# Two TensorE fillers of 384 and 256 columns in a recommendation kernel (embedding gathers, pairwise products, top layer)

## The chip, the cores and the metric

The kernel runs on 8 cores of one Trainium2 chip. The batch of 2048 samples is split into 256 samples a core; the cores do not talk to each other. The metric is the device time of the slowest core in microseconds (us), median of several runs. Engines: PE is TensorE (PEld its weight loads), DVE is VectorE, ACT is ScalarE, POOL is GpSimd, SP is SyncE.

## The reference

Each sample has 13 dense features and 26 indices. The dense ones go through a small network, each index picks a row of 64 numbers from its table, and the products of every two of the 26 rows, with the network's 64 outputs, go through a top layer of 256 outputs:

```python
x = jax.nn.relu(dense_features @ W0 + b0)
x = jax.nn.relu(x @ W1 + b1)
dense_out = jax.nn.relu(x @ W2 + b2)
emb = jax.vmap(lambda t, idx: t[idx], in_axes=(0, 1), out_axes=1)(tables, sparse_features)
gram = jnp.einsum('bid,bjd->bij', emb, emb)
interact = gram[:, TRIU_I, TRIU_J]
features = jnp.concatenate([dense_out, interact], axis=1)
return features @ Wt + bt
```

All of it is fp32.

## The kernel before, in words

A core's 256 samples are worked through in eight stages of 32 samples (two halves of 16, u = 0 and 1). The rows of the tables are fetched by indirect DMAs that GpSimd issues (line 340), 52 in all, each for 128 rows, with a memset of a scratch tile between two of them (line 339). Each pair of gathers (u = 0 and 1) fills a tile that TensorE transposes (line 438) into PSUM; VectorE copies the turned rows to the tile `embT` (lines 263 to 287). TensorE then multiplies these rows by each other ("products": line 455 for the first seven stages, line 463 for the last one), VectorE and ScalarE pick the products out of PSUM into `feat` (line 303, half of the samples each as a rule), and after every four stages TensorE runs the top layer over `feat` (line 482), VectorE copies the result (line 384) and SyncE stores it (line 318). The last stage is cut into three batches of rows (n = 7, 8 and 9 in the steps below, `LAST` is 7) and two pieces of products (n = 7 and 8), so that little is left to do behind the last gather.

The order of TensorE's work is a list, written out by hand in `pe_steps` (lines 115 to 135). A step is ("T", batch, i) for a transpose, ("G", piece, 0, QUADS) for products, ("W", group, t0, t1) for a part of the top layer, and ("F", n) for a filler. A filler (lines 487 to 489) is a matmul of the identity with 512 columns of the network's weights into a PSUM tile that nobody reads any more; its result is not used. It waits for nothing and nothing waits for it, except that TensorE takes its instructions in order. fp32 matmuls run as two passes each, which the profile counts as two instructions; the transposes run as one.

The end of the list, which the change touches, is: transposes ("T", 7, 0), products of stage 6, one filler, transposes ("T", 8, 0), one filler, products ("G", 7), transposes ("T", 9, 0) of the last gathered rows, one filler, products ("G", 8), and the two parts of the top layer for the second group of stages.

What the steps wait for: transposes for their gather (line 437); products for VectorE's copy of the turned rows (line 448) and, from n = 2 on, for ScalarE's evacuation of the piece before the last (lines 449 and 450); the first part of the top layer (tiles 0 to 4) for the evacuations of the piece before the last, the second part (tiles 5 and 6) for those of the last piece (lines 478 to 480). VectorE's list at the end (lines 153 to 155) is: copy of batch 7, half an evacuation of stage 6, copy of batch 8, the other half, half an evacuation of piece 7, copy of batch 9 (the last rows), the other half of piece 7, the evacuation of piece 8, the copy of the result.

Of the kernel before, what the change touches and what calls it, by code (L numbers as in the profile page):

```python
# [44 lines left out]
QUADS = S // QUAD  # L45
# [3 lines left out]
TILES = (FIELDS + LEAD) // QUAD  # L49
# [29 lines left out]
LAST_T = TILES - CHUNK // QUAD  # L79
# [35 lines left out]
def pe_steps():  # L115


    steps = [("M", 0), ("M", 1), ("M", 2)]
    for b in range(LAST):
        takes = [("T", b, i) for i in range(len(BATCHES[b]))]  # L120
        if b > 0:
            takes.insert(2, ("G", b - 1, 0, QUADS))
        steps += takes


    half = TILES // 2 + 1
    for step, at in [(("W", 0, 0, half), ("T", 5, 2)), (("W", 0, half, TILES), ("T", 6, 0)), (("F", 1), ("G", 5, 0, QUADS)),
                     (("F", 2), ("T", 6, 2))]:
        steps.insert(steps.index(at) + 1, step)


    n, group = LAST, len(TOPS) - 1
    steps += [("T", n, 0), ("G", n - 1, 0, QUADS), ("F", 1), ("T", n + 1, 0), ("F", 1), ("G", n, 0, QUADS),
              ("T", n + 2, 0), ("F", 1), ("G", n + 1, 0, QUADS), ("W", group, 0, LAST_T), ("W", group, LAST_T, TILES)]
    return steps


PE_STEPS = pe_steps()


# [36 lines left out]
def build_program():  # L177
    nc = bass.Bass("TRN2", target_bir_lowering=False)
# [11 lines left out]
    with ctx:  # L190
        def sb(name, shape, dt=FP32):
            return ctx.enter_context(nc.sbuf_tensor(name, shape, dt))

        def pb(name, shape, dt=FP32):
            return ctx.enter_context(nc.psum_tensor(name, shape, dt))
# [18 lines left out]
        ident = sb("ident_sb", [P, P])  # L214
        xw0 = sb("xw0_sb", [DENSE, B + H0])
        mlp = sb("mlp_sb", [P, N_MLP])
# [13 lines left out]
        out_ps = [pb(f"out_ps_{i}", [P, 512]) for i in range(2)]  # L230
# [178 lines left out]
        def _(pe):  # L409
# [74 lines left out]
                if t1 == TILES:  # L484
                    last.then_inc(top_in_psum, 1)

            def fill(n):
                for _ in range(n):
                    nc.tensor.matmul(out_ps[1][:, :], ident[:, :], mlp[:, 0:512], start=True, stop=True)  # L489


            for step, *at in PE_STEPS:
                if step == "M":
                    [layer_0, layer_1, layer_2][at[0]]()
                    if at[0] == 0:
                        pe.wait_ge(ident_in, 16)
                        pe.wait_ge(mlp_in, 16)
                elif step == "T":
                    transposes(*at)
                elif step == "G":  # L500
                    products(*at)
                elif step == "W":
                    top(*at)
                else:
                    fill(*at)
                if step == "M" and at[0] == 2:


                    pe.wait_ge(dense_ready, 1)
                    pe.wait_ge(consts_set, 1)  # L510
                    pe.wait_ge(zeros_set, 1)
# [41 lines left out]
```

## Time and profile before

| what | us |
|---|---|
| median of 3 runs | 94.25 |
| the runs | 94.24 to 94.38 |
| the profiled execution, its own time | 94.16 |
| its span on the slowest core (core 7) | 92.6 |
| spans of the eight cores | 91.9 to 92.6 |

The profile is one execution on its slowest core. Busy times over the span: TensorE 49.8 us (54%), its weight loads 35.3 us, VectorE 42.7 us, ScalarE 22.5 us, GpSimd 70.0 us (76%). A row of a timeline gives start and duration in us, engine, line of the kernel, operation, what is written and read, shapes, the count of instructions merged, and in brackets how long the engine was idle before and what ended that. A matmul's recorded end is modelled and lies behind the moment at which the next pass can start, so the spacing of starts says how long a pass holds the engine. The granted clock of TensorE is given as a share of 2.4 GHz: 1.00 is the upper level, 0.50 is 1.2 GHz.

### The profile page before, as it was taken

How to read it: one execution, taken by the hardware profiler on the slowest of the kernel's cores; microseconds unless marked ns; L12 is line 12 of the kernel's file. 1: busy time of each engine (PE TensorE's matmuls, PEld its weight loads, DVE VectorE, ACT ScalarE, POOL GpSimd, SP SyncE). 2: the span in 40 equal slices, each digit the busy share in tenths (PEclk: the TensorE clock that was granted, in tenths of full speed). 3: DMA queues.
4: the chain of work that ended last, by engine and by line, in shares of the span. 5: the costliest groups of instructions: out<-in, count | busy, mean ns of one | idle time of the engine just before them, and what ended most of it. 6: DMA issues, size and time to landing. Idle time of an engine off the chain costs nothing.

```text
span 92.6 us, 833 instructions; the slowest of 8 cores (91.9 to 92.6 us)
## 1 busy us (share of the span) xinstructions
PE 49.8 (54%) x182; PEld 35.3 (38%) x182; DVE 42.7 (46%) x105; ACT 22.5 (24%) x88; POOL 70.0 (76%) x104
## 2 busy tenths in 40 slices
PE   0059199531651193129311941108997795976980
PEld 0046188220630190019001900007684731643960
DVE  3366930019339406910592002990198037576721
ACT  0003800320043007000700061000350087257410
POOL 2357779898988889898989898989898989870000
PEclk9999999999755555555795555555569999999999
DMA  0989411010101010101010101010101210100001
GB/s 7 111 241 249 158 54 28 14 28 14 28 14 28 14 28 18 28 14 28 14 32 14 28 18 28 14 28 21 28 14 28 71 28 14 28 14 14 0 0 57
DMA packets 2590, 3.71 MB, mean 40 GB/s; under 512 B 1085, under 2 KB 1469, under 8 KB 2586
## 3 DMA queue, kind: packets, MB, share of 16 engines
q0 software_dynamic: 1696, 1.74, 9.9%
q1 hardware_dynamic: 602, 1.27, 4.9%
q10 hardware_dynamic: 288, 0.66, 3.7%
q14 instruction: 3, 0.02, 0.1%
q8 instruction: 1, 0.02, 0.1%
HBM read 3.41 MB, written 0.26 MB: 40 GB/s over the span
## 4 chain that ended last, share of the span: by engine, by line
POOL 61%; issue 12%; DMA 11%; PE 10%; POOLq 1%; DVE 1%; DVEq 0%
POOL emb L340 44%; POOL spacer L339 17%; DMA emb<-tables,row_idx 8%; PE out_ps L482 3%; DMA idx_sb<-idx 3%; PE gram_ps L455 3%; PE rowsT_ps L438 2%; POOLq L190 1%; PE gram_ps L463 1%; PE out_ps L489 1%; DVE out_sb L384 0%; DVE row_idx L362 0%; DVE table_no L357 0%; DVE clamped L359 0%; POOL spacer L331 0%
## 5 line engine op out<-in xcount | busy, mean ns | idle before, releaser
L340 POOL DMA_INDIRECT emb<-tables,row_idx x52 | 49.4, 950 | 9.7 <-issue 9.4
L303 ACT COPY feat<-gram_ps 32x48 f32<-32x48 f32 (+2 forms) x80 | 18.4, 229 | 50.9 <-PE gram_ps L455 47.3
L438 PE MATMUL rowsT_ps<-ident_sb,emb 128*128 128x128 f32 x26 | 8.9, 369 | 30.5 <-DMA emb<-tables,row_idx 29.4
L286 DVE COPY wideT<-rowsT_ps 64x384 f32<-64x384 f32 x14 | 11.3, 805 | 21.1 <-PE rowsT_ps L438 20.9
L339 POOL MEMSET spacer<- 128x384 f32 x44 | 19.2, 435 | 0.0
L438 PEld LDWEIGHTS rowsT_ps<-ident_sb,emb 128*128 128x128 f32 x26 | 4.2, 162 | 38.2 <-issue 38.2
L455 PE MATMUL gram_ps<-wideT,embT 128*128 128x200 f32 x56 | 17.6, 482 | 0.9 <-DVE embT L287 0.9
L303 DVE COPY feat<-gram_ps 32x48 f32<-32x48 f32 (+2 forms) x64 | 14.4, 225 | 2.8 <-PE gram_ps L463 1.0
L455 PEld LDWEIGHTS gram_ps<-wideT,embT 128*128 128x128 f32 x56 | 14.7, 280 | 1.6 <-issue 1.4
L267 DVE COPY embT<-rowsT_ps 128x128 f32<-128x128 f32 x2 | 0.7, 374 | 16.2 <-PE rowsT_ps L438 16.2
L287 DVE COPY embT<-rowsT_ps 128x384 f32<-128x384 f32 (+2 forms) x10 | 7.2, 725 | 1.6 <-PE rowsT_ps L438 1.5
L482 PE MATMUL out_ps<-w_top_sb,feat 128*128 128x256 f32 x28 | 7.8, 431 | 0.0
L414 PE MATMUL out_ps<-xw_sb 13*128 13x256 f32 x8 | 3.7, 646 | 5.7 <-DMA xw_sb<-xw 5.7
L482 PEld LDWEIGHTS out_ps<-w_top_sb,feat 128*128 128x128 f32 x28 | 5.9, 220 | 1.1 <-issue 0.2
L423 PE MATMUL out_ps<-h,mlp_sb 128*128 128x256 f32 x16 | 5.1, 489 | 1.9 <-ACT h L392 1.9
L489 PE MATMUL out_ps<-mlp_sb,ident_sb 128*128 128x512 f32 x12 | 6.0, 593 | 0.0
L423 PEld LDWEIGHTS out_ps<-h,mlp_sb 128*128 128x128 f32 x16 | 4.0, 257 | 3.3 <-issue 2.6
L414 PEld LDWEIGHTS out_ps<-xw_sb 13*128 13x128 f32 x8 | 2.5, 325 | 6.3 <-issue 5.7
L392 ACT ACTIVATE h<-out_ps,mlp_sb 128x256 f32<-128x256 f32 x6 | 2.4, 474 | 5.4 <-PE out_ps L423 5.4
L366 DVE MEMSET wideT<- 64x3584 f32 x1 | 3.0, 3045 | 0.8 <-issue 0.8
L367 DVE MEMSET wideT<- 64x3584 f32 x1 | 3.0, 3045 | 0.8 <-issue 0.8
L392 ACT ACT_TABLE_LOAD x1 | 1.3, 1283 | 8.4 <-DMA mlp_sb<-mlp 8.4
(23 smaller groups left out, 14.3 us busy)
## 6 DMA issues: line engine op xcount, KB each, us to landing
w_top_sb<-w_top SPq DMA_DIRECT2D x1, 896.0 KB, 10.4
emb<-tables,row_idx POOLq DMA_INDIRECT x52, 2.5
mlp_sb<-mlp ACTq DMA_DIRECT2D x1, 579.5 KB, 6.7
out<-out_sb SPq DMA_DIRECT2D x2, 128.0 KB, 1.8
ident_sb<-ident ACTq DMA_DIRECT2D x1, 64.0 KB, 3.0
idx_sb<-idx SPq DMA_DIRECT2D x1, 52.0 KB, 2.8
xw_sb<-xw SPq DMA_DIRECT2D x1, 39.0 KB
unread<-tables,first_row POOLq DMA_INDIRECT x1, 9.8
```

Of the source, the lines that this page charges most:

```text
L286: copy(wideT[half, u, st, :, f0:f0 + nf].rearrange("p s x -> p x s"), turned[half, :, :])
L287: return copy(dst, turned.unsqueeze(1).broadcast_to(dst.shape))
L303: last = copy(dst[FP * g:FP * (g + 1), t:t1, :, :, s], gram[FP * s:FP * (s + 1), :, :, src:src + QUAD * (t1 - t - 1) + 1:QUAD].rearrange(" ...
L339: nc.gpsimd.memset(spacer[:, U * r + u, :], 0.0)
L340: nc.gpsimd.indirect_dma_start(emb[:, r, u, :], None, tables_d[:, :], bass.IndirectOffsetOnAxis(ap=row_idx[:, U * r + u:U * r + u + 1], ax ...
L392: return nc.scalar.activation(out, in_, ACT.Relu, bias=bias[0:out.shape[0], col:col + 1])
L414: last = nc.tensor.matmul(out_ps[c // 2][:, c % 2 * B:(c % 2 + 1) * B], xw0[:, B + c * P:B + (c + 1) * P], xw0[:, 0:B], start=True, stop=True)
L423: last = nc.tensor.matmul(out_ps[0][:, m * B:(m + 1) * B], w1[:, c, m * P:(m + 1) * P], h0[:, c, :], start=(c == 0), stop=(c == H0 // P - 1))
L438: last = nc.tensor.transpose(rowsT_ps[b % 2][:, i * P:(i + 1) * P], emb[:, r, :, :].rearrange("p u e -> p (u e)"), ident[:, :])
L455: last = nc.tensor.matmul(gram_ps[:, n % 2, a * U * P:a * U * P + U * w], quad.rearrange("p s f -> p (s f)"), wideT[:, :, slot, a * QUAD:( ...
L482: last = nc.tensor.matmul(out_ps[0][0:m, 0:OUT], feat[:, t, b0:b0 + m], w_top[:, t, :], start=(t == 0), stop=(t == TILES - 1))
L489: nc.tensor.matmul(out_ps[1][:, :], ident[:, :], mlp[:, 0:512], start=True, stop=True)
```

## The change

The argument of an "F" step is no longer a count of fillers but the number of columns of one filler. The first four fillers (one behind the products of stage 5, two behind ("T", 6, 2), one behind the products of stage 6) keep 512 columns; the count of two becomes two steps. The filler behind ("T", 8, 0) gets 384 columns, and the one behind ("T", 9, 0) gets 256.

```diff
     half = TILES // 2 + 1
-    for step, at in [(("W", 0, 0, half), ("T", 5, 2)), (("W", 0, half, TILES), ("T", 6, 0)), (("F", 1), ("G", 5, 0, QUADS)),
-                     (("F", 2), ("T", 6, 2))]:
+    for step, at in [(("W", 0, 0, half), ("T", 5, 2)), (("W", 0, half, TILES), ("T", 6, 0)), (("F", 512), ("G", 5, 0, QUADS)),
+                     (("F", 512), ("T", 6, 2)), (("F", 512), ("T", 6, 2))]:
         steps.insert(steps.index(at) + 1, step)
...
     n, group = LAST, len(TOPS) - 1
-    steps += [("T", n, 0), ("G", n - 1, 0, QUADS), ("F", 1), ("T", n + 1, 0), ("F", 1), ("G", n, 0, QUADS),
-              ("T", n + 2, 0), ("F", 1), ("G", n + 1, 0, QUADS), ("W", group, 0, LAST_T), ("W", group, LAST_T, TILES)]
+    steps += [("T", n, 0), ("G", n - 1, 0, QUADS), ("F", 512), ("T", n + 1, 0), ("F", 384), ("G", n, 0, QUADS),
+              ("T", n + 2, 0), ("F", 256), ("G", n + 1, 0, QUADS), ("W", group, 0, LAST_T), ("W", group, LAST_T, TILES)]
     return steps
...
-            def fill(n):
-                for _ in range(n):
-                    nc.tensor.matmul(out_ps[1][:, :], ident[:, :], mlp[:, 0:512], start=True, stop=True)
+            def fill(columns):
+                nc.tensor.matmul(out_ps[1][:, 0:columns], ident[:, :], mlp[:, 0:columns], start=True, stop=True)
```

## Rows read from the trace of the kernel before

**Rows 1.** The page's first line: the span and its spread over the cores
```profile
span 92.6 us, 833 instructions; the slowest of 8 cores (91.9 to 92.6 us)
```

**Rows 2.** The chain that ended last, from 81.9 us: start, us, what
```profile
82.05 2.42 DMA emb<-tables,row_idx
...
84.59 0.30 PE rowsT_ps L438
84.89 0.86 PE out_ps L489 x2
85.76 1.01 PE gram_ps L463 x16
86.77 3.23 PE out_ps L482 x14
```

**Rows 3.** The page, 40 slices of 2.3 us: TensorE's granted clock in tenths
```profile
PEclk9999999999755555555795555555569999999999
```

**Rows 4.** Timeline of TensorE's matmuls, from 78.3 us to the end
```profile
78.39 0.30 PE L438 MATMUL rowsT_ps<-ident_sb,emb 128*128 128x128 f32 x1 [1.15 <-DMA emb<-tables,row_idx]
78.62 1.59 PE L455 MATMUL gram_ps<-wideT,embT 128*128 128x200 f32 x8
...
81.47 0.30 PE L438 MATMUL rowsT_ps<-ident_sb,emb 128*128 128x128 f32 x1 [0.40 <-DMA emb<-tables,row_idx]
81.61 1.02 PE L489 MATMUL out_ps<-mlp_sb,ident_sb 128*128 128x512 f32 x2
82.74 1.11 PE L463 MATMUL gram_ps<-embT 64*128 64x68 f32 x16
...
84.73 1.02 PE L489 MATMUL out_ps<-mlp_sb,ident_sb 128*128 128x512 f32 x2
85.69 1.08 PE L463 MATMUL gram_ps<-embT 64*128 64x32 f32 x16
86.70 3.29 PE L482 MATMUL out_ps<-w_top_sb,feat 128*128 128x256 f32 x14
```

**Rows 5.** The same timeline in narrow windows, so that single passes show
```profile
85.16 0.59 PE L489 MATMUL out_ps<-mlp_sb,ident_sb 128*128 128x512 f32 x1
...
88.53 1.46 PE L482 MATMUL out_ps<-w_top_sb,feat 128*128 128x256 f32 x6
...
88.96 1.03 PE L482 MATMUL out_ps<-w_top_sb,feat 128*128 128x256 f32 x4
```

**Rows 6.** Timeline of VectorE around the last two batches
```profile
81.88 0.61 DVE L287 COPY embT<-rowsT_ps 128x256 f32<-128x256 f32 x1 [0.57 <-PE rowsT_ps L438]
...
85.00 0.38 DVE L287 COPY embT<-rowsT_ps 128x128 f32<-128x128 f32 x1 [0.17 <-PE rowsT_ps L438]
85.41 0.89 DVE L303 COPY feat<-gram_ps 32x32 f32<-32x32 f32 x4
86.88 1.53 DVE L303 COPY feat<-gram_ps 32x16 f32<-32x16 f32 x8 [0.59 <-PE gram_ps L463]
```

**Rows 7.** Timeline of TensorE's weight loads for the last products but one
```profile
82.71 1.00 PEld L463 LDWEIGHTS gram_ps<-embT 64*128 64x128 f32 x16 [0.91 <-issue]
```

**Rows 8.** Timeline of VectorE and TensorE at the first products (n = 0)
```profile
23.05 0.81 DVE L287 COPY embT<-rowsT_ps 128x384 f32<-128x384 f32 x1
...
24.00 0.41 PE L455 MATMUL gram_ps<-wideT,embT 128*128 128x200 f32 x1 [0.88 <-DVE embT L287]
```

**Rows 9.** Timeline of TensorE: products of stage 5 at the lower clock
```profile
63.25 3.01 PE L455 MATMUL gram_ps<-wideT,embT 128*128 128x200 f32 x8
```

**Rows 10.** Busy time by stretch: window, length, engines (instructions), granted clock, DMA, GB/s; 70:90: core 0
```profile
17.00:24.00 7.00, 2.15 (x10) 1.28 (x11) 3.38 (x6) 0.88 (x3) 6.32 (x9) 1.00 0.10 23
24.00:25.00 1.00, 1.00 (x4) 1.00 (x5) 0.00 (x0) 0.00 (x0) 0.83 (x3) 0.74 0.09 18
...
78.00:90.00 12.00, 10.35 (x63) 7.06 (x63) 6.67 (x28) 5.32 (x26) 4.50 (x7) 1.00 0.05 11
...
70.00:90.00 20.00, 15.61 (x82) 9.68 (x80) 10.77 (x37) 8.86 (x40) 11.37 (x17) 1.00 0.09 21
```

## The prediction

> **What bounds the kernel now.** I read the spans of the cores first. The slowest has a span of 92.6 us and the fastest of 91.9 us [rows 1], so no single core is ill, and any effect that is alike on all cores shows in full in the time. The profiled execution took 94.16 us, 0.09 us under the median of 94.25 us, and some 1.5 us of it lie outside the span. I make the sum as a difference and take it from the median.
>
> The second view is the chain of waits [rows 2]. Up to 82.05 us it is GpSimd issuing gathers one behind the other; the change has no instruction there. Then the last gather's transfer takes 2.42 us, and from 84.59 us on the chain is TensorE alone: the last transposes, the last filler with 0.86 us, 16 passes of products with 1.01 us, 14 passes of the top layer with 3.23 us, and then VectorE's copy of the result. So the filler of step ("T", n + 2, 0) is on the path that sets the end, by this view. The question is how much of its 0.86 us is really there, since the products behind it wait for something else as well: VectorE's copy of the transposed rows. The filler before it, behind ("T", n + 1, 0), is not in the chain.
>
> The third view is the clock in slices [rows 3]: the granted clock is at the upper of its levels, 2.4 GHz, from before 70 us to the end. All durations below are for that level.
>
> **The change part by part.** *New notation.* Four fillers keep 512 columns as they were; ("F", 2) becomes two steps of 512 at the same place. The passes come in the same order and number, without a wait, a semaphore or a DMA more. I cost it at nothing, without any need of cover.
>
> *What a filler costs.* One filler is two passes. The last one starts at 84.73 us [rows 4] and its second pass at 85.16 us [rows 5], so a pass of 512 columns holds TensorE 0.43 us and the filler feeds until 84.73 + 2 x 0.43 = 85.59 us. For 256 columns I take the top layer's passes: six of them from 88.53 us on take 1.46 us, four of them from 88.96 us on 1.03 us [rows 5], so two passes take 0.43 us, one 0.215 us. That is half, so columns set the cost. For 384 columns I interpolate 0.32 us a pass. The Trainium skill (TensorE: Matmul & The Clock Gate, "Back-to-back issue gap") gives about N/2.4 + 2.5 ns for a pass at the upper level, 0.216 us for 512 columns. By that figure the last filler would be over at 85.16 us, before the copy that the products also wait for, and the change would gain nothing: 94.25 us. The rows show twice the figure for this fp32 filler, so the measurement decides.
>
> *The last filler, 512 to 256.* It feeds until 84.73 + 2 x 0.215 = 85.16 us, 0.43 us earlier. The products need VectorE's copy too, which starts at 85.00 us and ends at 85.38 us [rows 6]. Today their first matmul starts at 85.69 us [rows 4], 0.31 us behind that copy and 0.10 us behind the end of the filler's feeding. What they would take behind the copy alone is to be read from the step before, where the same products stand behind the same two waits (lines 448 to 450): copy from 81.88 to 82.49 us [rows 6], filler fed until 81.61 + 0.86 = 82.47 us [rows 4], weight load at 82.71 us, matmul at 82.74 us [rows 4, 7]. There the matmul comes 0.27 us behind the filler's feeding, not 0.10, so the filler is not what it waited for; it was the copy, and the price from the end of the copy to the first matmul is 0.25 us. So the last products can start at 85.38 + 0.25 = 85.63 us instead of 85.69: a gain of **0.06 us**. The other 0.37 us of the filler's shortening turn into a pause in which TensorE waits for VectorE.
>
> The bounds: at the most, the price behind the copy is 0.14 us, as at the first products, whose copy ends at 23.05 + 0.81 = 23.86 us with the first matmul at 24.00 us [rows 8]; that would be a gain of 0.31 - 0.14 = 0.17 us. Those products have one semaphore wait fewer (n is 0, line 449), which is why I stay with the nearer row. At the least, the gain is nothing, or a loss of 0.03 us: the group of 16 passes behind a pause took 1.11 us, the one right behind a filler 1.08 us [rows 4].
>
> *What is late next.* The top layer starts at 86.70 us behind the products [rows 4]. Its first part waits also for VectorE's evacuation of the piece before, which ends at 85.41 + 0.89 = 86.30 us [rows 6]. With the 0.22 us from that copy's end at 82.49 us to the weight load at 82.71 us, the top layer could start at 86.52 us, so 0.18 us of gain pass through before this becomes the bound. The second part of the top layer starts at 88.96 us [rows 5] and waits for evacuations that end at 86.88 + 1.53 = 88.41 us [rows 6]; these start behind the products, move with them, and have 0.55 us of room. The copy of the result and the store behind it move along.
>
> *The filler before it, 512 to 384.* It feeds until 81.61 + 2 x 0.32 = 82.25 us instead of 82.47. The products behind it start at 82.71 us because of the copy that ends at 82.49 us, as shown. So nothing moves: the cover is that copy. If it were gone, up to 0.22 us could be gained on these products, but they are not in the chain, since the last transposes wait for the gather that lands at 82.05 + 2.42 = 84.47 us [rows 2].
>
> The sum: 0 + 0.06 + 0 = 0.06 us of gain, 94.25 - 0.06 = **94.19 us**. Against the profiled execution that is 94.10 us. A measurement of this kernel can tell about 0.2%, 0.19 us, from no change, so this forecast is "same".
>
> **The rivals.**
>
> *No gain (94.25 us).* The products' start is set by the copy alone already, or the top layer's start by the evacuation that ends at 86.30 us. For it: that end is only 0.40 us ahead of the top layer's start. Against it: the matmul at 85.69 us stands 0.31 us behind its copy, the one at 82.74 us only 0.25 us [rows 4, 6]. The page's figure for a pass leads to this case too.
>
> *More gain (94.08 us).* Behind a shorter filler the products follow the copy in 0.14 us, as at 24.00 us [rows 8]. Against it: the products at 82.71 us, with the same waits, did not.
>
> *The clock falls (97.1 us), slower.* The fillers compute nothing that is used; what they leave behind is a busy TensorE. With less of it, the granted clock could fall to 1.2 GHz about 86 us, just ahead of the top layer. The price: eight passes of products took 3.01 us at the lower level and 1.59 us at the upper one [rows 4, 9], a factor of 1.89; the top layer's 3.29 us [rows 4] become 6.2, and the time 94.2 + 2.9 = 97.1 us. It decides if one core alone falls, as the slowest sets the time. For it: the clock did fall on this core at about 24.5 us, after a stretch of 7 us in which TensorE was busy for 2.15 [rows 10]. The Trainium skill (TensorE: Matmul & The Clock Gate, "HAM oscillation — how this bites in real kernels") has pauses between bursts, in which TensorE waits for a transfer, bring back the lower level; by it, a change that lengthens pauses is a risk, and the fall at 24.5 us agrees with it. Against it here: from 78 to 90 us TensorE is busy for 10.35 of 12 us, and the clock stays up on all eight cores over 70 to 90 us (rows like core 0's for each) [rows 10]. The change takes 0.22 + 0.43 us from these, and what is left, some 9.7 of 12 us, is a far denser stretch than the one ahead of the fall. Its new pauses are 82.25 to 82.71 and 85.16 to 85.63 us, under 0.5 us, where the pause of 1.15 us before 78.39 us [rows 4] cost no clock.
>
> **How the numbers follow.** The forecast gets 0.62, no gain 0.17, more gain 0.10, the falling clock 0.08; 0.03 is left for a shift of either sign that I do not see. The range takes in the first three: from the largest gain against the profiled execution, 94.16 - 0.17 = 93.99, to the highest run shown, 94.38, with the loss of 0.03 us, 94.41; rounded outwards, 93.98 to 94.42 us. The falling clock is left out. Faster by over 0.2% means below 94.06 us: the edge of the third case and half of the rest, 0.05. Slower means above 94.44 us: the clock, and the other half of the rest, 0.09. Same: 0.86.
>
> **What would show it.** In the changed kernel's profile the last filler's second pass should start 0.21 to 0.22 us behind its first, the last products 0.25 us behind the end of VectorE's copy, and the top layer 1.01 us behind them, as now. The products behind the 384 filler should start 1.27 us behind their transposes (81.47 to 82.74 us), as now. The chain should have VectorE's copy in the place of the last filler. The forecast is wrong if the clock shows less than 1.00 on any core between 80 and 90 us, if the last products start more than 0.1 us sooner behind their transposes, or if the top layer no longer follows the products.

## The result, and the profile after

The changed kernel takes 96.91 us, median of 4 executions (95.79 to 97.56), against 94.25 us for the kernel before beside it (94.09 to 94.38). The ratio is 1.023, with a 95% interval of 1.012 to 1.034: slower, though this first measurement leaves open whether by more than 2%. A second one, the last of the experiments, gives 1.026 (1.022 to 1.031). These intervals leave out executions in which one die as a whole looks slower than the other; what happens here hits single cores on both dies, so below I give all executions and count cores.

The list of cores of the profiled execution (97.02 us) shows where to look. Its columns are the span and the mean granted clock:

```profile
core 0: 92.0 us, clock 0.777
core 1: 94.0 us, clock 0.762
core 2: 93.8 us, clock 0.764
core 3: 91.8 us, clock 0.777
core 4: 94.0 us, clock 0.764
core 5: 95.5 us, clock 0.768
core 6: 92.2 us, clock 0.778
core 7: 94.2 us, clock 0.746
```

Three cores (0, 3 and 6) are as fast as any core before [rows 1]; five are at 93.8 to 95.5 us, and the slowest sets the time. Core 3 and core 5 ran the same program, so the page of core 5, with its granted clock in 40 slices of 2.4 us, tells what differs:

```profile
PEclk9999999999955555555555795555899999975589
```

In the last five slices (7, 5, 5, 8, 9) the clock leaves its upper level and comes back, where before it stayed up [rows 3]. The busy times by stretch of core 5 say it in numbers (window, length, TensorE, its weight loads, VectorE, ScalarE, GpSimd, granted clock, DMA share, GB/s):

```profile
84.00:85.00 1.00, 0.28 (x2) 0.31 (x3) 0.83 (x4) 0.95 (x5) 0.00 (x0) 0.79 0.03 10
85.00:91.00 6.00, 6.00 (x27) 4.66 (x27) 2.64 (x13) 2.16 (x12) 0.00 (x0) 0.50 0.00 0
91.00:92.00 1.00, 1.00 (x5) 0.86 (x4) 0.00 (x0) 0.00 (x0) 0.00 (x0) 0.80 0.00 0
```

The clock falls between 84 and 85 us (a mean of 0.79 over that stretch), stays at 1.2 GHz for all of 85 to 91 us, and returns in the stretch after, with the top layer still running. The timeline of TensorE on core 5 has the price:

```profile
84.72 0.45 PE L438 MATMUL rowsT_ps<-ident_sb,emb 128*128 128x128 f32 x1 [0.82 <-DMA emb<-tables,row_idx]
84.96 1.06 PE L488 MATMUL out_ps<-mlp_sb,ident_sb 128*128 128x256 f32 x2
85.95 1.92 PE L463 MATMUL gram_ps<-embT 64*128 64x32 f32 x16
87.80 5.05 PE L482 MATMUL out_ps<-w_top_sb,feat 128*128 128x256 f32 x14
```

The last products take 1.92 us and the top layer 5.05, against 1.08 and 3.29 [rows 4]: 0.84 + 1.76 = 2.6 us more on the path. That is most of the 2.9 us by which this span of 95.5 us is longer than the longest before. The rest is two times 0.13 us: the transposes start later here (84.72 against 84.59 us), and the filler, slowed as well, holds the products back (1.23 us from the transposes to the products, against 1.10 before). On core 1 the clock fell later, and only the top layer paid, by the same view:

```profile
86.39 4.97 PE L482 MATMUL out_ps<-w_top_sb,feat 128*128 128x256 f32 x14
```

Cores 2, 4 and 7 are like core 1 (4.95 to 4.98 us). On core 3, where the clock stayed up, the end of the chain of waits (start, us, what) shows the step that the prediction worked out:

```profile
84.22 0.38 DVE embT L287
84.61 0.25 issue
84.86 1.08 PE gram_ps L463 x16
85.94 3.23 PE out_ps L482 x14
```

VectorE's copy stands where the last filler stood [rows 2]. The last products start 0.26 us behind its end (84.22 + 0.38 = 84.60), against 0.31 us before. So the gain was there, 0.05 us, and where the clock fell it was lost many times over.

### The profile page after: what moved, and what is told of

The parts are those of the page before. It is cut to its first block, busy times and chain, and to the rows that moved or that the text cites. A ratio compares the mean times of both kernels' runs of the same rounds, so it can differ in the third digit from the quotient of the medians.

```text
span 95.5 us, 833 instructions; the slowest of 8 cores (91.8 to 95.5 us)
## 1 busy us (share of the span) xinstructions
PE 52.8 (55%) x182; PEld 38.3 (40%) x182; DVE 42.8 (45%) x105; ACT 22.5 (24%) x88; POOL 70.0 (73%) x104
## 3 DMA queue, kind: packets, MB, share of 16 engines
q1 hardware_dynamic: 602, 1.27, 4.5%
## 4 chain that ended last, share of the span: by engine, by line
POOL 68%; issue 13%; PE 9%; DMA 6%; POOLq 1%; DVE 1%; DVEq 0%
POOL emb L340 49%; POOL spacer L339 19%; PE out_ps L482 5%; DMA idx_sb<-idx 3%; DMA emb<-tables,row_idx 3%; PE gram_ps L463 2%; POOLq L190 1%; PE out_ps L488 1%; PE rowsT_ps L438 0%; DVE out_sb L384 0%; DVE row_idx L362 0%; DVE table_no L357 0%; DVE clamped L359 0%; POOL spacer L331 0%; DVEq L383 0%
## 5 line engine op out<-in xcount | busy, mean ns | idle before, releaser
L455 PE MATMUL gram_ps<-wideT,embT 128*128 128x200 f32 x56 | 18.2, 494 | 7.9 <-issue 5.4
L482 PE MATMUL out_ps<-w_top_sb,feat 128*128 128x256 f32 x28 | 9.0, 480 | 0.0
L423 PE MATMUL out_ps<-h,mlp_sb 128*128 128x256 f32 x16 | 5.8, 540 | 3.1 <-ACT h L392 3.1
L482 PEld LDWEIGHTS out_ps<-w_top_sb,feat 128*128 128x128 f32 x28 | 6.7, 250 | 1.5 <-issue 0.2
L423 PEld LDWEIGHTS out_ps<-h,mlp_sb 128*128 128x128 f32 x16 | 4.5, 288 | 4.7 <-issue 3.8
L488 PE MATMUL out_ps<-mlp_sb,ident_sb 128*128 128x512 f32 (+2 forms) x12 | 5.8, 582 | 0.0
L463 PEld LDWEIGHTS gram_ps<-embT 64*128 64x128 f32 x32 | 2.8, 256 | 1.5 <-issue 1.5
L366 DVE MEMSET wideT<- 64x3584 f32 x1 | 3.0, 3045 | 0.8 <-issue 0.8
```

The costliest lines, as they stand in the source:

```text
L423: last = nc.tensor.matmul(out_ps[0][:, m * B:(m + 1) * B], w1[:, c, m * P:(m + 1) * P], h0[:, c, :], start=(c == 0), stop=(c == H0 // P - 1))
L455: last = nc.tensor.matmul(gram_ps[:, n % 2, a * U * P:a * U * P + U * w], quad.rearrange("p s f -> p (s f)"), wideT[:, :, slot, a * QUAD:( ...
L463: last = nc.tensor.matmul(gram_ps[:, n % 2, at:at + w], quad.rearrange("p s f -> p (s f)"), quad[:, :, f0:f1], start=True, stop=True)
L482: last = nc.tensor.matmul(out_ps[0][0:m, 0:OUT], feat[:, t, b0:b0 + m], w_top[:, t, :], start=(t == 0), stop=(t == TILES - 1))
L488: nc.tensor.matmul(out_ps[1][:, 0:columns], ident[:, :], mlp[:, 0:columns], start=True, stop=True)
```

## The experiments

Each kernel differs from the changed one in the fillers of the end alone; no useful work is left out. The diffs are against the changed kernel, cut to the steps that differ. A core is counted as fallen if its span is over 93.1 us; before, the profiled spans were at most 92.6. In the profiled executions this mark agrees with the clock, core by core, in all kernels but two, which are named below: a later gather or a longer path can take a core over the mark too. The kernels below ran in three sessions on three chips, each beside the kernel before, and the table at the end has the count of that one too.

**Which of the two fillers.** First, the last one with 512 columns again:

```diff
-              ("T", n + 2, 0), ("F", 256), ("G", n + 1, 0, QUADS),
+              ("T", n + 2, 0), ("F", 512), ("G", n + 1, 0, QUADS),
```

> Only the filler behind T(n+1) is short (384); the last one has 512 columns again. Theory A (the last filler's missing passes let the clock fall): no core falls about 86 to 87 us, time 94.2 to 94.4 us. Theory B (the 384 filler lets it fall, as core 5 of the changed kernel fell at 84.6 us, ahead of the last filler): some core still falls about 84 to 85 us, and such executions take 95 to 97.5 us. Theory C (the clock falls by chance, whatever the fillers): like the changed kernel, 95.8 to 97.6 us.

Measured: 94.08 and 94.17 us, and four executions of 96.41 to 97.17 us, in each of which one or two cores were over the mark, 7 of 48 in all, against 1 of 88 of the kernel before beside it. The execution that was profiled is one without a fall. Theory A is down: the last filler is not alone to blame.

Then the other one with 512 columns again:

```diff
-("F", 512), ("T", n + 1, 0), ("F", 384), ("G", n, 0, QUADS),
+("F", 512), ("T", n + 1, 0), ("F", 512), ("G", n, 0, QUADS),
```

> Only the last filler is short (256); the one behind T(n+1) has 512 columns again. Theory A: cores still fall about 86 to 87 us, time 95.8 to 97 us. Theory B: no core falls, 94.2 us, with the last products 0.05 us sooner behind their transposes. Theory C: 95.8 to 97.6 us. If no core falls, the gain of the prediction shows alone: 94.2 against 94.25 us.

Measured: 95.17 to 97.18 us (median 96.97) over six executions, 23 of 48 cores fallen. So theory B is down as well; each of the two, shortened alone, is enough to let cores fall. The last one does so more often, but it had lost 256 columns and the other only 128. So in a further kernel the first one got 256 columns, with 512 in the last:

> The filler behind T(n+1) has 256 columns, the last one 512. If the first of the two counts for the clock as the last one does, about as many cores fall as with 512 and 256 (23 of 48), now more of them ahead of the last products, about 84 to 86 us, and the executions take 95 to 97.5 us. If only the last filler counts, 94.2 us. On cores that do not fall the products of piece 7 start as in the kernel before, 0.26 us behind VectorE's copy, and nothing is gained.

Measured: 97.03 to 97.42 us, 11 of 32 cores fallen, against 4 of 136 of the kernel before beside it. So this filler counts too; whether it counts less than the last one (11 of 32 against 23 of 48) is not to be told from so few. A fall on core 1 of its profiled execution comes ahead of the last filler, and then the filler itself is slow on the path, 1.92 us instead of 1.02 [rows 4], as TensorE's timeline on that core has it:

```profile
84.71 1.92 PE L488 MATMUL out_ps<-mlp_sb,ident_sb 128*128 128x512 f32 x2
86.56 1.92 PE L463 MATMUL gram_ps<-embT 64*128 64x32 f32 x16
```

**Neither filler.**

```diff
-("T", n + 1, 0), ("F", 384), ("G", n, 0, QUADS),
-              ("T", n + 2, 0), ("F", 256), ("G", n + 1, 0, QUADS),
+("T", n + 1, 0), ("G", n, 0, QUADS),
+              ("T", n + 2, 0), ("G", n + 1, 0, QUADS),
```

> Both of these fillers are left out. If lack of TensorE work lets the clock fall, it falls on most or all cores, between 83 and 87 us, and the time is 96.5 to 98 us, in no execution under 95.5. If the fillers only cost time on the path, 94.2 us, as with the changed kernel's gain.

Measured: 96.78 to 97.21 us and one of 100.0; all 32 cores fallen. That execution of 100.0 us, with one core at 98.4, has no profile and stays unexplained.

**The missing work given back elsewhere.** This is the decisive one: the changed kernel, with both short fillers, and one filler more in the pause in which TensorE waits for the last gather.

```diff
-              ("T", n + 2, 0), ("F", 256),
+              ("F", 384), ("T", n + 2, 0), ("F", 256),
```

> The changed kernel with one filler of 384 columns more, in the pause of TensorE ahead of the last transposes, where it holds up nothing (0.64 us in a pause of 0.74 us). If lack of TensorE work is what lets the clock fall, it stays at 1.00 on all cores from 70 us on, the last products start 0.25 us behind VectorE's copy (0.05 us sooner than before), and the time is 94.2 us. If something else in the change costs the time (the shorter filler itself, the new order of code), it stays at 96 to 97 us.

Measured: 93.78 to 94.30 us, median 94.00, none of 48 cores fallen; the kernel before beside it had a median of 94.19 us over 11 executions. TensorE's timeline on its slowest core:

```profile
83.36 0.91 PE L488 MATMUL out_ps<-mlp_sb,ident_sb 128*128 128x384 f32 x2
84.31 0.30 PE L438 MATMUL rowsT_ps<-ident_sb,emb 128*128 128x128 f32 x1
84.45 0.60 PE L488 MATMUL out_ps<-mlp_sb,ident_sb 128*128 128x256 f32 x2
85.35 1.08 PE L463 MATMUL gram_ps<-embT 64*128 64x32 f32 x16 [0.30 <-ACT feat L303]
86.36 3.29 PE L482 MATMUL out_ps<-w_top_sb,feat 128*128 128x256 f32 x14
```

The last products start 1.04 us behind their transposes, against 1.10 before [rows 2, 4] (84.59 to 85.69), and the top layer is back at 3.29 us. The shorter fillers themselves cost nothing; what cost the time was the clock, which fell where the work that they took away from TensorE was not given back.

**Busy, but with small passes.** The prediction had held that TensorE stays busy enough. To test what that row is worth, the last filler was cut into four of 32 columns, with 512 columns in the one before:

```diff
+("T", n + 2, 0), ("F", 32), ("F", 32), ("F", 32), ("F", 32), ("G", n + 1, 0, QUADS),
```

> The filler behind T(n+1) has 512 columns; the last one is replaced by four fillers of 32 columns, eight passes whose weight loads alone, at some 0.11 us each as between transposes, hold TensorE about as long (0.87 us) as the one filler of 512 columns does (0.86 us). Theory A1 (what keeps the clock up is that TensorE is busy by its records, as the prediction read it): about one core in 100 falls, as with the kernel before, 94.2 to 94.3 us. Theory A2 (busy time by the records is the wrong row; long passes are needed): as many cores fall as with no last filler at all (the next kernel), 95 to 97.5 us.

The kernel to hold it against has 512 columns in the one before and no last filler:

> The filler behind T(n+1) has 512 columns; the last one is left out. More cores fall than the 23 of 48 with 256 columns there, and fewer than the 32 of 32 with both fillers left out; 96 to 97.5 us. A core that does not fall has its last products 0.257 us behind VectorE's copy.

Measured: 96.64 to 97.29 us with 18 of 32 cores fallen for the small passes, 95.41 to 97.03 us with 26 of 32 for no last filler (1 of 56 for the kernel before beside them). On core 5 of the first the passes hold TensorE as planned:

```profile
83.77 0.30 PE L438 MATMUL rowsT_ps<-ident_sb,emb 128*128 128x128 f32 x1 [0.76 <-DMA emb<-tables,row_idx]
83.90 0.98 PE L488 MATMUL out_ps<-mlp_sb,ident_sb 128*128 128x32 f32 x8
84.81 1.08 PE L463 MATMUL gram_ps<-embT 64*128 64x32 f32 x16
85.82 4.98 PE L482 MATMUL out_ps<-w_top_sb,feat 128*128 128x256 f32 x14
```

There is no pause ahead of the products (83.90 + 0.98 is past 84.81 us), and yet the top layer takes 4.98 us. The pause ahead of the last transposes, 0.76 us here, is about that of core 1 of the kernel before, and the two pauses ahead of it are shorter than there (0.71 and 0.19 us against 0.77 and 0.34):

```profile
83.86 0.30 PE L438 MATMUL rowsT_ps<-ident_sb,emb 128*128 128x128 f32 x1 [0.70 <-DMA emb<-tables,row_idx]
```

Three views by stretch, first this core 5, then core 4 of the same execution, then that core 1 of the kernel before, in the same columns as above:

```profile
78.00:85.50 7.50, 6.44 (x51) 4.69 (x52) 5.16 (x19) 3.65 (x16) 3.72 (x5) 1.00 0.07 18
85.50:89.50 4.00, 4.00 (x17) 3.21 (x16) 1.43 (x8) 1.45 (x8) 0.00 (x0) 0.57 0.00 0
```

```profile
78.00:85.50 7.50, 6.16 (x43) 4.34 (x43) 4.69 (x17) 3.56 (x16) 4.19 (x7) 1.00 0.08 18
85.50:89.50 4.00, 4.00 (x30) 3.40 (x30) 1.90 (x11) 1.50 (x9) 0.00 (x0) 1.00 0.00 0
```

```profile
78.00:85.50 7.50, 6.36 (x42) 3.89 (x43) 5.09 (x19) 3.64 (x16) 3.77 (x6) 1.00 0.08 18
85.50:89.50 4.00, 3.75 (x24) 2.99 (x22) 1.62 (x10) 1.45 (x8) 0.00 (x0) 1.00 0.00 0
```

TensorE's records are busy for 6.44 of 7.5 us on core 5, and the clock falls behind them (0.57 in the next stretch). They are busy for 6.16 us on core 4 and for 6.36 in the kernel before, and there it stays. So neither busy time by the records nor a longer pause tells whether the clock stays. Theory A1 is down. A2, as many falls as without any last filler, stays open: 18 of 32 is fewer than 26 of 32, but so few executions do not tell the two apart. What kind of work the chip does go by is not settled by these runs.

**Where the work stands.** With 384 columns behind ("T", n + 1, 0), 384 in the pause and none behind the last transposes:

```diff
-              ("T", n + 2, 0), ("F", 256), ("G", n + 1, 0, QUADS),
+              ("F", 384), ("T", n + 2, 0), ("G", n + 1, 0, QUADS),
```

> The filler behind T(n+1) has 384 columns, one of 384 stands in the pause ahead of the last transposes, and none behind them. If it matters only how much the fillers add up to over the last stage (768 columns, against 640 in the changed kernel and 896 with 384 and 512), a few cores fall, fewer than the 17 of 32 of the changed kernel and more than the 7 of 48 with 384 and 512: most executions 95 to 97 us. If a filler behind the last transposes is needed, as many fall as without any there (f2).

Measured: 95.23 to 96.87 us, 11 of 32 cores over the mark, between the two bounds. One of the 11 is no fall: core 7 of the profiled execution, at 93.5 us, got its last gathered rows over a microsecond later than the others and kept its clock:

```profile
85.57 0.27 PE L438 MATMUL rowsT_ps<-ident_sb,emb 128*128 128x128 f32 x1
87.59 3.29 PE L482 MATMUL out_ps<-w_top_sb,feat 128*128 128x256 f32 x14
```

That is fewer than the 26 of 32 of the other kernel without a filler behind the last transposes, so what stands behind them does not decide alone. Three kernels whose fillers in the last stage have 768 columns in all (this one, 256 with 512, and 512 with 256) had 10 or 11 of 32, 11 of 32 and 23 of 48, on three chips.

**The price of the last filler on the path.** It stands twice with 512 columns here, and the filler before it has 512 too:

```diff
-              ("T", n + 2, 0), ("F", 256),
+              ("T", n + 2, 0), ("F", 512), ("F", 512),
```

> The filler behind T(n+1) has 512 columns; the last one stands twice. The clock falls on no core. If the path is as the prediction had it (the last products start 0.10 us behind the end of the filler's feeding), they start 0.86 us later than in the kernel before and the time is 95.1 us. If the filler hides beside other work, 94.2 us.

Measured: 94.84 us (94.71 to 95.04; ratio 1.008, interval 1.005 to 1.010), all cores at 92.5 to 93.5 us. With this longer path 10 of 32 cores are over the mark, but in the profiled execution the clock is at 1.00 on all eight from 70 to 91 us. TensorE's timeline on the slowest core:

```profile
84.11 0.30 PE L438 MATMUL rowsT_ps<-ident_sb,emb 128*128 128x128 f32 x1 [0.72 <-DMA emb<-tables,row_idx]
84.25 1.88 PE L488 MATMUL out_ps<-mlp_sb,ident_sb 128*128 128x512 f32 x4
86.06 1.08 PE L463 MATMUL gram_ps<-embT 64*128 64x32 f32 x16
```

From the transposes to the products it is 1.95 us, 0.85 more than the 1.10 before: the path is as expected. The time moved by 0.63 us only (94.84 against 94.21 beside it), not by the 0.86 expected. In the profiled executions the last transposes start earlier here, at 84.11 us on the slowest core instead of 84.59 [rows 2]; that the scatter of the last gather explains the rest is likely, but not shown.

**A safer version, and the changed kernel again.** With 512, 384 in the pause and 256:

> The filler behind T(n+1) has 512 columns, one of 384 stands in the pause ahead of the last transposes, the last one has 256. No core falls in any execution; the last products start 0.257 us behind VectorE's copy. 94.0 to 94.2 us, 0 to 0.1 us under the kernel before where that has no fall.

> The changed kernel once more, beside the others on one chip. About half of the cores fall (17 of 32 in its first four executions), at least one in every execution: 95.2 to 97.6 us, median about 96.9. If the first runs were bad luck, most executions are at 94.2 us.

Measured: 94.16 us, none of 96 cores fallen in 12 executions (ratio 0.998, interval 0.995 to 1.001); and 96.85 us for the changed kernel (96.31 to 97.15), 32 of 48 cores fallen. All results in one table, in the order of the columns that the fillers of a row add up to, most first. T(n+1) is ("T", 8, 0) and T(n+2) is ("T", 9, 0):

| behind T(n+1) / in the pause / behind T(n+2) | cores over 93.1 us | the kernel before, beside it | median us |
|---|---|---|---|
| 512 / - / 512, 512 | 10 of 32 (longer path, no fall in the profile) | 1 of 56 | 94.84 |
| 512 / 384 / 256 | 0 of 96 | 4 of 136 | 94.16 |
| 384 / 384 / 256 | 0 of 48 | 1 of 88 | 94.00 |
| 512 / - / 512 (before) | 6 of 280 in all | - | 94.2 |
| 384 / - / 512 | 7 of 48 | 1 of 88 | 96.63 |
| 384 / 384 / - | 11 of 32 (one of them no fall) | 1 of 56 | 96.59 |
| 256 / - / 512 | 11 of 32 | 4 of 136 | 97.33 |
| 512 / - / 256 | 23 of 48 | 1 of 88 | 96.97 |
| 512 / - / four of 32 | 18 of 32 | 1 of 56 | 96.97 |
| 384 / - / 256 (changed) | 17 of 32, then 32 of 48 | not listed, then 4 of 136 | 96.91, 96.85 |
| 512 / - / - | 26 of 32 | 1 of 56 | 96.89 |
| - / - / - | 32 of 32 | 1 of 88 | 97.16 |

The row of the kernel before is the surprise: 3 of its 39 executions took 95.26, 95.63 and 97.10 us, with one core each far behind the others (93.7, 94.1 and 95.5 us). Three more cores are over the mark by 0.1 us. No profile of these executions is on record, so that they are falls of the same kind is not shown. Theory C (chance alone, whatever the fillers) is down; but the fillers of the kernel before had little to spare, as 128 columns less in one of them gave 7 of 48 instead of 1 of 88.

Neither version with the filler in the pause is clear of the kernel before by its interval (0.9989, 0.997 to 1.001, for the first). No execution of their 18 fell; at the rate of the kernel before, 3 in 39, that would happen by chance about one time in four, so that they are safer than that kernel is likely, but not shown. That they are safer than the changed kernel is: 0 of 144 cores against 49 of 80.

## Why the prediction was wrong, point by point

- **The new notation costs nothing:** right; the profile has the same 833 instructions.
- **What a filler costs:** right. The shortened last filler, two passes from 83.92 us on core 3, was out of the way before the copy ended at 84.60 us, as TensorE's timeline there shows:

```profile
83.92 0.60 PE L488 MATMUL out_ps<-mlp_sb,ident_sb 128*128 128x256 f32 x2
```

- **The gain on the path, 0.06 us:** right in mechanism and size. On the three cores whose clock stayed up the products start 1.04 to 1.07 us behind their transposes, on the cores before 1.09 to 1.10, so it was 0.02 to 0.06 us. The bound of 0.17 us was not approached.
- **What is late next, and the filler of 384:** right. The top layer still followed the products by 1.01 us (86.36 behind 85.35 us with the filler in the pause), and the products behind the 384 filler start 1.25 to 1.27 us behind their transposes, as before. What this filler did move is the clock, by the kernel with 384 and 512 columns.
- **The clock:** this step failed. The text gave the fall a chance of 0.08 and kept its price out of the sum because "what is left, some 9.7 of 12 us, is a far denser stretch than the one ahead of the fall", and because the new pauses were under 0.5 us. In the first four executions 17 of 32 cores were over the mark. The kernel with small passes shows that this row was the wrong one: at 6.44 of 7.5 us busy, and with no pause behind the last transposes, cores fell all the same. The 12 us also took in the top layer, which runs when the clock has fallen already or is falling; up to 85.5 us the same core before was busy for 5.86 of 7.5 us:

```profile
78.00:85.50 7.50, 5.86 (x33) 3.51 (x33) 4.49 (x17) 3.65 (x17) 4.50 (x7) 1.00 0.09 18
```

  Before the change the clock stayed up in the one execution that was profiled; I read that as room to spare, and the 3 executions of 39 over 95 us suggest that there was hardly any.
- **One event instead of eight:** the rival said that one core falling decides, but its chance was not worked out over eight cores. With 7 of 48, the mildest case, the chance that all eight stay up is 0.85 to the eighth, 0.28, if they fall independently, so some core falls in about three executions of four (four of six did).
- **The price of the fall, 2.9 us:** right in mechanism, the size off. The median moved by 2.66 us, and the slowest profiled core paid 2.6. The term took the whole top layer at the lower level, 6.2 us; it took 5.05, since the clock came back while it ran, and part of the loss lay in the last products instead, 0.84 us. That 97.1 us came near the 96.91 measured is in part these two errors against each other. Where the clock was down for nearly all of the top layer, as on core 6 of the kernel with small passes, it did take 6.19 us.
- **The range:** it was built from the three cases with the clock up, 93.98 to 94.42 us, and the four executions took 95.79 us or more.

The Trainium skill (TensorE: Matmul & The Clock Gate, "HAM oscillation — how this bites in real kernels") has pauses between bursts, in which TensorE waits for a transfer, bring back the lower level, and the prediction called the change a risk by it. The runs agree in part: the filler in that pause ended the falls, 0 of 48. But in the kernel with small passes cores fell with the pauses of the kernel before (0.76 against 0.70 us), so here longer pauses are not what a fall needs.

## What to carry to other kernels

Work that exists only to keep the clock up has to be judged by the clock, over many executions and all cores, not by its place on the path: shortening it can gain hundredths of a microsecond and lose microseconds. One profile with the clock up says nothing about how near the edge it is; take some of the work away and count the cores that fall. Where such work is in the way, move it into a pause in which the engine waits for something else, instead of cutting it, and do not make it less: 384 and 384 columns, without the 256 at the end, let 10 or 11 of 32 cores fall.

## What was not expected of the hardware

With small passes the granted clock fell behind a stretch in which TensorE's records were busy for 6.44 of 7.5 us, and it fell on some cores and not on others of the same execution, with the same program (three of eight stayed up, as in the changed kernel's). In the changed kernel's profile it came back with the top layer still running on every core that fell, so a fall cost 1.7 us (4.97 against 3.29) to 2.6 us and not the 2.9 us of a whole top layer.
